# Attention values a whole key step at a time, two steps behind, with earlier first loads and an earlier first shift

## The edit

- Values: one group of four matmuls of 512 columns for each key step, in place of two groups of four with 256 columns. The group of step kt - 2 stands between the two halves of the scores of step kt; before, the second half of kt - 2 stood ahead of step kt and the first half of kt - 1 between its halves.
- ScalarE takes a slot's output after the first exponential of step 1 of the next slot, instead of after step 0.
- The first two slots' stacks are loaded from ScalarE's queue in stage A, in small portions in each step, instead of from SyncE's queue in one go.
- The early search of stage A covers 21 query tiles instead of 18; the searches that opened stage B are gone. The first slot's shift is computed, turned and loaded within the early search.

```diff
-EARLY = KT + AHEAD
+EARLY = KT + LEAD
...
+            def load_early(i, s):
+
+                n = group(i, s) - GROUPS - 1
+                if n not in (0, 1):
+                    return
+                if s % MB == n == 0:
+                    for k in range(2):
+                        act.wait_ge(parts_out[k], 16 * PARTS * GROUPS // 2)
+                        act.wait_ge(fold_out[k], 16 * PARTS * KD * GROUPS // 2)
+                for first, r in (((0, 0), (0, 1)), ((0, 2), (HALF, 0)), ((HALF, 1),), ((HALF, 2),))[s % MB]:
+                    load_stack_part(act, parts_dram, fold_dram, q_st[n], k_st[n], f_st[n], stack_in[n], n, 0, first, r)
+                    if first:
+                        load_high_folds(act, fold2_dram, f_st[n], high_in[n], n, r)
...
+                if qt == KT - 1:
+                    dve.wait_ge(near_read, KT)
+                    for step in range(6):
+                        shift_chain(dve, nc, step, 0, chunk_max[0], shift, neg_max, shift_rest, shift_step, None, None)
+                if qt == SHIFT_AT - 1:
+                    dve.wait_ge(shift_mm, 1)
+                    nc.vector.tensor_copy(shift_rows[:], turned_ps[0:SHIFTS * KT, 0:P]).then_inc(shift_read, 1)
...
-                    if kt == 0 and not known(slot, 0):
-                        take_o(slot - 1, (u - 1) % 2)
+                        if kt == 1 and half == 0 and not known(slot, 0):
+                            take_o(slot - 1, (u - 1) % 2)
...
-            def values(slot, u, kt, half):
-
-                if kt == half == 0:
+            def values(slot, u, kt):
+
+                if kt == 0:
...
-                pe.wait_ge(exp_done, slot * 2 * KT + 2 * kt + half + 1)
+                pe.wait_ge(exp_done, slot * 2 * KT + 2 * kt + 2)
                 for c in range(QC):
-                    q = half * (L // 2) + c * OQ
-                    last = nc.tensor.matmul(o_ps[VW * c:VW * (c + 1), half * OQ:(half + 1) * OQ], vh[u][:, kt, :],
-                                            probs[kt % P_BUFS][:, q:q + OQ],
-                                            start=(kt == half == 0), stop=(kt == KT - 1 and half == 1), tile_position=(0, VW * c))
-                if half:
-                    last.then_inc(pv_mm, 1)
+                    of_c = probs[kt % P_BUFS][:].rearrange("p (h c q) -> p c h q", h=2, c=QC)[:, c]
+                    last = nc.tensor.matmul(o_ps[VW * c:VW * (c + 1), :].rearrange("p (h q) -> p h q", h=2), vh[u][:, kt, :], of_c,
+                                            start=(kt == 0), stop=(kt == KT - 1), tile_position=(0, VW * c))
+                last.then_inc(pv_mm, 1)
...
                     for j in range(QC):
-                        if j == 0:
-                            values_behind(slot, u, kt - 2, 1)
                         if j == 2:
-                            values_behind(slot, u, kt - 1, 0)
+                            values_behind(slot, u, kt - 2)
```

More of the change, by code:

```diff
@@ L54 @@
 WIDE = 3
-AHEAD = 2
 LOWEST = -3.0e38
 LEAD = 5
-EARLY = KT + AHEAD
+EARLY = KT + LEAD
 P_BUFS = 4
@@ L135, in routed_attention_kernel @@
         counts = keep("counts", [P, (TILES + 1) * T])
+        neg_max = keep("neg_max", [P, KT])
+        shift_rest = keep("shift_rest", [P, 2, KT])
+        shift_rows = keep("shift_rows", [SHIFTS * KT, P], F16)
+        shift_step = top.enter_context(nc.semaphore("shift_step"))
+        shift_read = top.enter_context(nc.semaphore("shift_read"))
+        shift_in = top.enter_context(nc.semaphore("shift_in"))
         stage_a(nc, x, w_qkv, b_qkv, w_out, b_out, sigs_t, wqk_cols, bqk_cols, bv_cols, rope, ident, rank, dispatch, token_id,
                 units, own_head, parts_dram, fold_dram, fold2_dram, xn_dram, v_sb, onehot, ident_sb, ident_h, wout_sb, bout_row, dispatch_sb,
-                id_sb, q_st, k_st, f_st, stack_in, vh, shift, ones, before, chunk_max, exp_scale, counts)
+                id_sb, q_st, k_st, f_st, stack_in, vh, shift, ones, before, chunk_max, exp_scale, counts,
+                neg_max, shift_rest, shift_rows, shift_step, shift_read, shift_in)
         ffn_sb = v_sb
@@ L152, in routed_attention_kernel @@
                 o_moved, rden_done, rden_out, rden_in, normed, rden_dram, onehot, ident_sb, ident_h,
-                dispatch_sb, id_sb, q_st, k_st, f_st, stack_in, vh, shift, ones, before, chunk_max, exp_scale, counts)
+                dispatch_sb, id_sb, q_st, k_st, f_st, stack_in, vh, shift, ones, before, chunk_max, exp_scale, counts,
+                neg_max, shift_rest, shift_rows, shift_step, shift_read, shift_in)
         stage_c(nc, out, o_t, rden_t, o_acc, den, rden, o_moved, rden_done, rden_out, rden_in, normed, rden_dram,
@@ L160, in folded, with load_stack_part, rows, load_stacks @@
     return qt % 4 != 0
-def load_stacks(sp, parts_dram, fold_dram, q_st, k_st, f_st, signal, h, b):
-    def rows(dram, a, which, h, cols):
+def load_stack_part(engine, parts_dram, fold_dram, q_st, k_st, f_st, signal, h, b, first, r):
+    def rows(dram, a, which, cols):
         return dram[a, which * D:(which + 1) * D].rearrange("(e h d) n -> e h d n", e=2, h=H)[:, h, :, cols]
-    for first in (0, HALF):
[L169 to L182, removed]
+    qa, ka = PAIRS[r]
+    to = slice(first + r * DH, first + (r + 1) * DH)
+    own = slice(b * L, (b + 1) * L)
+    engine.dma_start(q_st[to, :], rows(parts_dram, qa, 0, own)).then_inc(signal, 16)
+    engine.dma_start(k_st[to, :], rows(parts_dram, ka, 1, own)).then_inc(signal, 16)
+    if first == 0:
+        engine.dma_start(f_st[to, :], rows(fold_dram[:, :, b], ka, 0, slice(0, 2 * QCOLS))).then_inc(signal, 16)
+def load_stacks(engine, parts_dram, fold_dram, q_st, k_st, f_st, signal, h, b):
+    for first in (0, HALF):
+        for r in range(len(PAIRS)):
+            load_stack_part(engine, parts_dram, fold_dram, q_st, k_st, f_st, signal, h, b, first, r)
+def load_high_folds(engine, fold2_dram, f_st, signal, h, r):
+    of = fold2_dram[PAIRS[r][1]].rearrange("(e h d) n -> e h d n", e=2, h=H)[:, h]
+    engine.dma_start(f_st[HALF + r * DH:HALF + (r + 1) * DH, :], of).then_inc(signal, 16)
 def take_rden(dve, nc, slot, u, den, rden, o_moved, rden_done, rden_out):
@@ L193, in take_rden, with shift_chain @@
     nc.vector.reciprocal(rden[a][:], den[a][:]).then_inc(rden_done, 1)
+def shift_chain(dve, nc, step, slot, maxima, shift, neg_max, shift_rest, shift_step, wide_read, last_read):
+    part = [shift[:, a * KT:(a + 1) * KT] for a in range(SHIFTS)]
+    if step == 0:
+        if last_read is not None:
+            dve.wait_ge(wide_read, last_read)
+        ins = nc.vector.tensor_reduce(neg_max[:], maxima[:], AX_X, ALU.max, negate=True)
+    else:
+        dve.wait_ge(shift_step, slot * 6 + step)
+        if step == 1:
+            ins = nc.vector.tensor_scalar(part[0], neg_max[:], 1.0 / SHIFT_UNITS[0], None, ALU.mult)
+        elif step == 2:
+            ins = nc.vector.scalar_tensor_tensor(shift_rest[:, 0, :], part[0], -SHIFT_UNITS[0], neg_max[:],
+                                                 ALU.mult, ALU.add)
+        elif step == 3:
+            ins = nc.vector.tensor_scalar(part[1], shift_rest[:, 0, :], 1.0 / SHIFT_UNITS[1], None, ALU.mult)
+        elif step == 4:
+            ins = nc.vector.scalar_tensor_tensor(shift_rest[:, 1, :], part[1], -SHIFT_UNITS[1], shift_rest[:, 0, :],
+                                                 ALU.mult, ALU.add)
+        else:
+            ins = nc.vector.tensor_scalar(part[2], shift_rest[:, 1, :], 1.0 / SHIFT_UNITS[2], None, ALU.mult)
+    ins.then_inc(shift_step, 1)
 def move_o(sp, slot, o_acc, o_t, o_moved):
@@ L237, in stage_a @@
             units, own_head, parts_dram, fold_dram, fold2_dram, xn_dram, v_sb, onehot, ident_sb, ident_h, wout_sb, bout_row, dispatch_sb,
-            id_sb, q_st, k_st, f_st, stack_in, vh, shift, ones, before, chunk_max, exp_scale, counts):
+            id_sb, q_st, k_st, f_st, stack_in, vh, shift, ones, before, chunk_max, exp_scale, counts,
+                neg_max, shift_rest, shift_rows, shift_step, shift_read, shift_in):
     BODY = 2 * MB
@@ L312, in stage_a @@
         place_ps, bias_ps = pair_ps[0][:, 0:GROUP], pair_ps[0][:, GROUP:2 * GROUP]
+        turned_ps = pair_ps[1][:, 0:GROUP].bitcast(F16)[:, 0:P]
         far = [xt_sb[k][:].rearrange("p k n -> p (k n)") for k in range(2)]
@@ L328, in stage_a @@
         routed = sem("routed")
+        shift_mm = sem("shift_mm")
         placed_mm = sem("placed_mm")
@@ L372, in stage_a @@
         PLACE_AT = 8
+        SHIFT_AT = KT + 2
         def turn(k):
-            return k + (k >= 2 * PLACE_AT)
+            return k + (k >= 2 * PLACE_AT) + (k >= 2 * SHIFT_AT)
         def exists(i, s):
@@ L432, in step @@
                 G, g = group(i, s), s // MB % 2
[L433 to L442, removed]
                 if G + 1 < 2 * BODIES:
@@ L569, in step @@
                     scale_tables(group(i, s) + 1)
+                if exists(i, s):
+                    load_early(i, s)
             def squares():
```

(79 more changed lines are left out.)

## The program it belongs to

```python
xn = _layernorm(x, axis=-1)                      # x: (2, 2048, 256) float32
x = x + attn(xn, w_qkv, b_qkv, w_out, b_out) + ffn(xn, tile_sigs, W, b)

# attn, 16 heads of 16 columns
q, k = apply_rope(q), apply_rope(k)
w = jnp.einsum('bhqd,bhkd->bhqk', q, k * scale)
w = jax.nn.softmax(w, axis=-1)
o = jnp.einsum('bhqk,bhkd->bhqd', w, v)
...
# ffn, 8 experts
idx = jnp.argmax(jnp.einsum('bsd,td->bst', x, jnp.sign(tile_sigs)), axis=-1)
all_out = jnp.einsum('bsd,tde->bste', x, W) + b
```

## Where the time went without the edit

| | before |
|---|---|
| median of three | 1486.17 us (1485.0 to 1486.28) |
| profiled execution: time, span | 1485.69 us, 1483.9 us |
| TensorE busy | 1378.8 us (93%) |
| ScalarE busy | 1281.6 us (86%) |
| VectorE busy | 1224.0 us (82%) |
| value matmuls busy | 656.3 us, 8192 instructions |
| exponentials busy | 1016.0 us, 1024 instructions |

### Profiler output for the unedited kernel

The page is one execution under the profiler, slowest core; times in us unless marked ns, Lnnn a source line. Parts: engine busy times, 40 slices in busy tenths (PEclk is TensorE's granted clock), DMA queues, the critical chain, the costliest instruction groups (busy, mean ns, idle before and its releaser), DMA issues. The chain is left out here.

```text
span 1483.9 us, 33763 instructions
## 1 busy us (share of the span) xinstructions
PE 1378.8 (93%) x13020; PEld 451.8 (30%) x13020; DVE 1224.0 (82%) x2624; ACT 1281.6 (86%) x1631; POOL 341.9 (23%) x421
## 2 busy tenths in 40 slices
PE   5886799999999999999999999999999999998998
PEld 3452122223222232222322322223222222232226
DVE  5887898888888888888888888888888888888803
ACT  5654599999999899999999999999999999997991
POOL 2774135200110031001110211001100310004761
PEclk9997599999999999999999999999999999999999
DMA  5453201211221122112111122112211211113443
GB/s 181 152 175 113 93 28 47 75 47 55 68 62 51 47 64 63 50 47 60 55 56 44 54 68 62 51 47 61 67 49 48 59 55 51 35 39 122 74 64 121
DMA packets 81214, 102.35 MB, mean 69 GB/s; under 512 B 24353, under 2 KB 64689, under 8 KB 80542
## 3 DMA queue, kind: packets, MB, share of 16 engines
q1 hardware_dynamic: 63180, 69.15, 14.1%
q0 software_dynamic: 13296, 27.35, 8.0%
q10 hardware_dynamic: 4578, 3.71, 0.9%
HBM read 69.84 MB, written 25.46 MB: 64 GB/s over the span
## 5 line engine op out<-in xcount | busy, mean ns | idle before, releaser
L1280 ACT ACTIVATE probs<-st_ps 128x1024 f32<-128x1024 f32 x1024 | 1016.0, 1035 | 16.8 <-PE st_ps L1494 6.7
L1307 DVE TENSOR_REDUCE chunk_max<-wide_ps 128x1 f32<-128x512 f32 x1234 | 819.2, 685 | 150.3 <-PE wide_ps L1484 142.0
L1509 PE MATMUL o_ps<-probs,vh 128*32 128x256 f32 x8192 | 656.3, 392 | 18.5 <-ACT o_acc L1266 18.4
L1494 PE MATMUL st_ps<-q_st,k_st 51*128 51x512 f16 x2048 | 633.6, 384 | 0.0
L1484 PE MATMUL wide_ps<-k_st,q_st 48*128 48x512 f16 x1234 | 436.7, 385 | 7.9 <-DVE chunk_max L1307 4.4
L1484 PE MATMUL wide_ps<-f_st,q_st 48*128 48x512 f16 x742 | 285.3, 385 | 16.5 <-DVE chunk_max L1307 11.4
L1246 ACT ACTIVATE apart_abs<-wide_ps 128x512 f32<-128x512 f32 x371 | 225.5, 608 | 82.2 <-PE wide_ps L1484 55.8
L1509 PEld LDWEIGHTS o_ps<-probs,vh 128*32 128x32 f32 x8192 | 161.4, 108 | 367.5 <-issue 316.8
L1313 DVE CUSTOM_DVE_ANT_0 fold_sum<-wide_ps,apart_abs 128x512 bf16<-128x512 f32 x371 | 252.3, 680 | 2.1 <-PE wide_ps L1484 2.0
L1484 PEld LDWEIGHTS wide_ps<-k_st,q_st 48*128 48x128 f16 x1234 | 110.9, 93 | 303.9 <-issue 208.5
L1184 POOL COPY vh<-v_sb 128x256 f32<-128x256 f32 x32 | 12.5, 397 | 766.4 <-ACT o_acc L1266 758.1
(11 more groups left out here) (150 smaller groups left out, 748.0 us busy)
## 6 DMA issues: line engine op xcount, KB each, us to landing
q_st<-qk_parts SPq DMA_DIRECT2D x192, 64.0 KB
k_st<-qk_parts SPq DMA_DIRECT2D x192, 64.0 KB
qk_parts<-parts SPq DMA_DIRECT2D x16, 512.0 KB, 3.4
ffn_sorted<-y_tile SPq DMA_DIRECT2D x40, 128.0 KB, 2.0
xn<-xn_sb SPq DMA_DIRECT2D x8, 512.0 KB, 3.1
o_t<-o_acc SPq DMA_DIRECT2D x128, 32.0 KB
rden_t<-rden SPq DMA_DIRECT2D x32, 128.0 KB, 2.7
v_sb<-in_L_attn_x_dram SPq DMA_DIRECT2D x4, 1024.0 KB, 10.4
```

Source lines behind the costliest of these rows:

```text
L1280: nc.scalar.activation(probs[kt % P_BUFS][:, half * (L // 2):(half + 1) * (L // 2)], st_ps[half][:], ACT.Exp, scale=scale).then_inc(exp_do ...
L1307: nc.vector.tensor_reduce(maxima[:, qt, j:j + 1], wide_ps[k % WIDE][:], AX_X, ALU.max).then_inc(wide_read, 1)
L1494: mm = nc.tensor.matmul(st_ps[half][:, c * 512:(c + 1) * 512].rearrange("p (c q) -> p c q", c=2), k_st[u][HALF:HALF + RA, kt * P:(kt + 1) ...
L1509: last = nc.tensor.matmul(o_ps[VW * c:VW * (c + 1), half * OQ:(half + 1) * OQ], vh[u][:, kt, :], probs[kt % P_BUFS][:, q:q + OQ], start=(k ...
```

## Expected

TensorE, VectorE and ScalarE were taken to run close together, with ScalarE's 35.8 us a head staying. From 1486 us, 37 for the value groups and 6 at the border gave 1443 us, range 1412 to 1478.

## Measured

Change in run time: +6.4%.

The changed kernel is slower: 1581.28 us (1580.24 to 1584.79, four runs) against 1486.22 us (1485.0 to 1491.4, four runs) in the same comparison, a ratio of 1.0636 with a 95% interval of 1.0617 to 1.0656. The profiled execution spans 1579.5 us, 95.6 us more than the 1483.9 us of before.

A forecast was written before the change was run, and what follows sets the result against it.

The forecast's parts named there:

- TensorE is freed by 0.24 us a key step: Each key step: one whole value group replacing two of 0.64 us frees about 0.24 us, some 3.8 us of TensorE a head.
- a third of it appears as time: Per head: about a third of TensorE's freed 3.8 us shows, 1.2 us a head, 37 us over 31 heads.
- The price of the group: Whole value group on TensorE: 0.94 us plus about 0.1 of stagger, 1.04 us against 2 x 0.64.
- ScalarE's 35.8 us a head as the floor: Undisturbed ScalarE does four key steps in 8.95 us, 35.8 us a head, which stay, so little freed time appears directly.
- hardly a reserve to catch up: Per head: 4.4 us are lost where TensorE, with transposes, feed-forward and shift squeezed in, falls behind.
- the group makes ScalarE wait for the second half of the scores: Steps without a fold: 0.4 us each, 51 us in all; about 1530 us at worst, more likely 1500; chance of slower 0.17.
- the moved loads are even: First loads moved to ScalarE: they free the store queue but occupy ScalarE's issue, taken as even.
- three more early steps and an early shift gain about 6 us: Stage border: three more early steps cost about 3 x 1.2 us, the shift is ready beside them, about 6 us gained.

## Afterwards

### Why the prediction was wrong

The forecast was 1443 us, faster by 43; measured were 1581.3 us, slower by 95. The main cause is the whole value group, 85.2 us: with the old two groups, and the old place at which ScalarE copies a head's output, put back and all else left changed, the kernel took 1496.1 us. The mechanism is a ring through three search banks. With one value group a key step, four searches follow each other between two groups, and the fourth must wait until VectorE has read the first; only then comes the group, and only behind the group the first search of the next round. That ring takes 2.49 us, where TensorE's key step took 2.21 us before. The proof is in the place: with the read of the first search behind the group shortened to half, the kernel took 1508.7 us; with the same shortening of the last search ahead of the group, 1572.8 us, against the 1581.3 us of the changed kernel.

Point by point:

- That TensorE is freed by 0.24 us a key step, and that a third of it appears as time: this step failed. The price of the group was right: 1.04 us estimated, 1.06 us in the trace, with the next search 0.99 us after its start. Freed time was real as well, but smaller: an old group held the next search back by 0.57 us, so one of 0.99 us in place of two frees 0.15 us, and in the last head, which searches nothing, a step fell from 2.21 to 2.08 us. The main error lies elsewhere: I added up engine times and held ScalarE's 35.8 us a head as the floor. I did not follow the banks from one value group to the next: which search needs which bank, and what stands in TensorE's order behind a search that waits. The floor for four steps became 9.96 us instead of 8.95, four times the ring. The trace of before had the terms: 0.42 us from search to read, 0.69 of reading, 0.31 from the fourth search to the group and my 1.04 for the group make an estimate of 2.46 us a step.
- That TensorE, with the feed-forward's work squeezed in, has hardly a reserve to catch up: this was not settled. A head exceeded its undisturbed four-step pace by 40.2 - 35.8 = 4.4 us before and by 42.9 - 39.8 = 3.1 us after. The 1.3 us recovered are close to the 1.2 us I counted on, but no run shows that freed time of TensorE earned them, since a slower pace leaves more room to catch up by itself; and they stand against 4.0 us that the ring adds.
- That it ends slower if the group makes ScalarE wait for the second half of the scores, with 1530 us at worst: the wait appeared, 0.44 us in a step without a fold, and the time passed that worst case too. As the main cause it fell, since shortening one read of VectorE, with the group still between the halves, gave back 72.6 us. What is left then, 12.6 us over the kernel with the old groups, or some 21 us if 8.5 of the 72.6 us are plain relief of VectorE as at the other place, can be its doing; no run took that wait away alone.
- That the moved loads are even: wrong by 12 us. With the loads back on SyncE the kernel took 1569.4 us. One load holds ScalarE's issue for some 0.6 us. At the first six ScalarE did nothing else for 7.75 us: 3.8 us passed before the first load began, where the program waits for the stored parts, and 3.9 us with the six. VectorE stood still for 7.86 us there and TensorE for 1.44 us.
- That three more early steps and an early shift gain about 6 us: with the loads back on SyncE, the first exponential starts 36.2 us after ScalarE's read of the first early search, against 39.8 before (137.58 to 177.42). That is 3.7 us, the right sign and about half the size; no run isolated it in time.

The Trainium skill, page "Perfetto Trace Analysis", section "Optimizing Tensor Performance", advises letting independent matmul groups rotate through different PSUM banks, so that one is read while the next is made, and prefers larger matmuls where possible. The last head agrees with the second half (2.08 against 2.21 us); the rest of the kernel shows that a larger matmul can cost what the rotation gave. The same page, section "Optimization Strategy", says that the same gap repeating on the engine that should be saturated can mean that there is no room for the next tile, by the number or the size of the buffers. The trace agrees: TensorE, at 88% the busiest engine, waits 54.8 us between 300 and 1400 us for VectorE to read a search bank (3.2 us before), and four searches share three banks.

### What to carry to other kernels

When matmuls are merged into a longer block, write down TensorE's order between two such blocks and count the buffers that the other work there rotates through: with one item more than there are buffers, as here with four searches on three banks, the consumer's read adds to the block instead of running beside it. Add up that ring (first item, its read, the item that reuses its buffer, the block) and compare it with the step before adding up what an engine saves. A queue on an engine that computes isn't free: each transfer costs its issue time there, some 0.6 us in this kernel.

### What was not expected of the hardware

Relief of a busy engine, in equal amount, was worth 72.6 us at one place in the order and 8.5 us at another, in a kernel whose VectorE was busy 77% of the span. And in the looping steps, ScalarE's pair of exponentials grew from 1.94 to 2.12 us with no idle time marked ahead of it: a single one still takes 1.02 us, so the second starts 1.10 us behind the first instead of 0.92. A wait that short hides inside the joined row and shows only in the distance from start to start.
